# Two graph-network stages on one core: the leaky attention scores are built as a relu part, a mask and a bounds row

## The chip, the cores and the metric

One core of a Trainium2 chip. TensorE (PE) does the matmuls and transposes, VectorE (DVE), ScalarE (ACT) and GpSimd (POOL) the element work, SyncE (SP) issues the DMAs. The metric is the device time of one execution in microseconds, median of three.

## The reference, cut to what matters

There are 16 graphs of 512 nodes with 256 features. Each graph passes three attention layers (attention, layer norm, a 256-1024-256 feed-forward with gelu, layer norm) and then one last attention stage with another softmax axis. The change touches only the scores of the three layers:

```
for l in range(3):
    si = x @ attn_w[l, :d];  sj = x @ attn_w[l, d:]
    scores = si[:, :, None] + sj[:, None, :] + attn_b[l]
    scores = where(scores >= 0, scores, 0.2 * scores)      # leaky
    attn = softmax(where(mask, scores, -inf), axis=-1)
    h = layernorm(x + attn @ x);  x = layernorm(h + gelu(h @ W1 + b1) @ W2 + b2)
x = x + leaky(second attention of relu(layernorm(x)))
```

## The kernel before, in words

Nodes lie in four chunks of 128 (NC = 4). Scores are kept transposed in `probs` (128 x 4 x 512 f32): partition = neighbour j inside chunk j, column = node i. Graphs go in pairs, side 0 and side 1; a pair has six slots (three layers x two sides), and `slots` yields them. In slot n the feed-forward of step n runs on TensorE while the attention of step n+1 (the other side) is prepared and done. Each engine has its instruction order written out by hand; semaphores join them, and nothing is reordered. The first and the last pair are unrolled, the six pairs between run in a hardware loop.

Slots are of four kinds, and the order around the scores differs:

- regular (26 of them: layers 1 and 2 of side 0, layer 1 of side 1, and layer 0 of the first pair). TensorE: up 2, up 3, down 0, `scores_row`, down 1, up 4, down 2, `bound_rows`, up 5, down 3, up 6, `attend_out`.
- layer 0, side 1 of later pairs (7, `late`): as regular, but with the last attention's `final_out` of an older graph between `scores_row` and down 2.
- layer 0, side 0 of later pairs (7, `final` and `late`), and layer 2, side 1 (8, `final`; the last has no attention to prepare): TensorE has `scores_row`, up 5, down 3, `bound_rows`, up 6, down 4, up 7, `attend_out`.

The score chain of a step before the change:

1. `scores_row` (L374): four transposes write s_j as a row over all partitions into PSUM bank `ps_t[0]` (L357).
2. VectorE, `neighbour_max` (L821): scaled copies s_j8 = 0.8 s_j (L824) and s_j2 = 0.2 s_j; four masked row maxima (L827: a PSUM row plus `mask_nat` in SBUF); then small 128x4 operations `high` (L832), `top` (L834), `high` minus `top` (L837), `low` (L838).
3. `bound_rows` (L378): four transposes of `low` into `ps_t[0]`, four of `high` into `ps_t[1]`.
4. ScalarE, `low_row` (L642): copies the low row to SBUF.
5. VectorE, `bounded_scores` (L841): per chunk j max(high row + 0.8 s_j, low row) into `probs` (L856, q_ready). GpSimd adds the transposed mask to chunks 0 and 2 (`mask_scores`, L1161), VectorE to chunks 1 and 3 (L852).
6. ScalarE, `exps` (L646): exp per chunk with bias 0.2 s_j. `attend_out` (L384): 4 x 4 matmuls, each in two passes; the first output chunk waits for each exp in turn.
7. VectorE, `attention_sum` (L862): per output chunk, normalise (L867, L869), statistics (L873). In `final` slots `final_apply` (L945) stands between the chunks.

Other operations named below: the gelu residues gelu_lo (VectorE L902 for f = 1, 3, 4, GpSimd L1158 for the others), the gelus on ScalarE (L666, L674), token dots s_i, s_j on VectorE (L815, L817), the layer's scale and shift on GpSimd (L1134, L1137), `residual_shift` (L1150), `final_add` (L1170), a weight residue in the prologue (L1187), and the last stage's relu on ScalarE (L680). TensorE waits for all of q_ready after `attend_out` before it uses `ps_t` again.

## Time and profile before

| | value |
|---|---|
| time, 3 runs | median 2426.69 us (2425.89 to 2428.95) |
| profiled execution | span 2423.8 us from first to last instruction; the page gives no other time for it |
| VectorE busy | 1850.2 us (76%) |
| ScalarE busy | 1086.6 us (45%) |
| GpSimd busy | 926.1 us (38%) |
| DMA | 22 GB/s mean |
| TensorE clock granted, mean | 0.928 of full speed |

A timeline row gives start, duration, engine, line, operation, out<-in tiles and shapes, and in square brackets the idle time of that engine before it with what ended it. [...]

### The profile page before, as it was taken

How to read it: one execution, taken by the hardware profiler on the slowest of the kernel's cores; microseconds unless marked ns; L12 is line 12 of the kernel's file. 1: busy time of each engine (PE TensorE's matmuls, PEld its weight loads, DVE VectorE, ACT ScalarE, POOL GpSimd, SP SyncE). 2: the span in 40 equal slices, each digit the busy share in tenths (PEclk: the TensorE clock that was granted, in tenths of full speed). 3: DMA queues.
4: the chain of work that ended last, by engine and by line, in shares of the span. 5: the costliest groups of instructions: out<-in, count | busy, mean ns of one | idle time of the engine just before them, and what ended most of it. 6: DMA issues, size and time to landing. Idle time of an engine off the chain costs nothing.

```text
span 2423.8 us, 34901 instructions
## 1 busy us (share of the span) xinstructions
PE 2089.5 (86%) x11649; PEld 1778.6 (73%) x11649; DVE 1850.2 (76%) x4984; ACT 1086.6 (45%) x1668; POOL 926.1 (38%) x658
## 2 busy tenths in 40 slices
PE   3898888988899988999889988899888998889894
PEld 2777677877778766877767776778767786778783
DVE  6777887778787787777878778786788768877755
ACT  3444454434454445534444444544445444544341
POOL 2444433443344343343334333343334334333442
PEclk9899999999999999989999899989989999899997
DMA  4001100001000010000100010000100001000000
GB/s 139 18 18 44 43 4 12 14 18 44 11 18 1 18 44 11 18 1 27 36 10 18 1 53 11 10 18 8 46 10 9 18 18 40 5 13 23 1 1 18
DMA packets 40522, 52.85 MB, mean 22 GB/s; under 512 B 2906, under 2 KB 30852, under 8 KB 40324
## 3 DMA queue, kind: packets, MB, share of 16 engines
q1 hardware_dynamic: 40324, 50.37, 6.5%
q8 instruction: 105, 1.72, 0.3%
q14 instruction: 93, 0.76, 0.1%
HBM read 41.97 MB, written 8.39 MB: 21 GB/s over the span
## 4 chain that ended last, share of the span: by engine, by line
issue 34%; PE 27%; DVE 21%; POOL 15%; ACT 2%; DMA 0%; POOLq 0%; SPq 0%; DVEq 0%; ACTq 0%
PE ps_a L400 8%; PE ps_d L469 7%; PE ps_u L439 6%; POOL gelu_lo L1158 5%; DVE h_last L815 4%; DVE h_last L817 4%; POOL rstd L1125 3%; DVE normed L922 3%; PE ps_a L499 2%; POOL probs L1164 2%; PE ps_t L357 2%; DVE probs L966 2%; POOL normed L1141 1%; POOL x_res L1143 1%; POOL x_res L1150 1%
## 5 line engine op out<-in xcount | busy, mean ns | idle before, releaser
L666 ACT ACTIVATE g_full<-ps_u,vec_col 128x512 f32<-128x512 f32 x384 | 259.2, 687 | 782.5 <-PE ps_u L439 349.6
L469 PE MATMUL ps_d<-w_hi,gelu_hi 128*128 128x256 f32 x1536 | 483.4, 315 | 1.2 <-DVE gelu_lo L902 1.1
L469 PE MATMUL ps_d<-w_lo,gelu_hi 128*128 128x256 f32 x1536 | 458.3, 298 | 0.0
L469 PE MATMUL ps_d<-w_hi,gelu_lo 128*128 128x256 f32 x1536 | 457.6, 298 | 0.0
L1125 POOL TENSOR_TENSOR rstd<-var_eps,minus_half 128x4 f32<-128x4 f32 x128 | 136.9, 1069 | 683.4 <-DVE var_eps L787 683.4
L400 PE MATMUL ps_a<-x_nat,probs 128*128 128x257 f32 x1536 | 365.8, 390 | 32.6 <-DVE normed L869 27.7
L1158 POOL TENSOR_TENSOR gelu_lo<-g_full,gelu_hi 128x512 fp32r<-128x512 f32 x240 | 318.7, 1337 | 171.4 <-ACT gelu_hi L674 161.8
L400 PEld LDWEIGHTS ps_a<-x_nat,probs 128*128 128x128 f32 x1536 | 285.0, 191 | 106.8 <-DVE normed L869 34.1
L469 PEld LDWEIGHTS ps_d<-w_hi,gelu_hi 128*128 128x128 f32 x1536 | 320.7, 209 | 19.1 <-DVE gelu_lo L902 3.8
L469 PEld LDWEIGHTS ps_d<-w_lo,gelu_hi 128*128 128x128 f32 x1536 | 322.4, 210 | 7.0
L469 PEld LDWEIGHTS ps_d<-w_hi,gelu_lo 128*128 128x128 f32 x1536 | 321.5, 209 | 0.0
L1164 POOL TENSOR_TENSOR probs<-probs,mask_t 128x512 f32<-128x512 f32 x96 | 130.5, 1360 | 434.5 <-DVE probs L856 427.7
L439 PE MATMUL ps_u<-h_hi,w_hi 128*128 128x512 f32 x576 | 246.9, 429 | 18.0 <-ACT g_full L666 18.0
L439 PE MATMUL ps_u<-h_lo,w_hi 128*128 128x512 f32 x576 | 233.8, 406 | 0.0
L439 PE MATMUL ps_u<-h_hi,w_lo 128*128 128x512 f32 x576 | 232.5, 404 | 0.0
L674 ACT ACTIVATE gelu_hi<-ps_u,vec_col 128x512 fp32r<-128x512 f32 x336 | 230.0, 685 | 4.4 <-PE ps_d L469 4.4
L499 PE MATMUL ps_a<-wh,probs 128*128 128x256 f32 x512 | 130.3, 412 | 50.9 <-DVE wh L996 30.0
L856 DVE SCALAR_TENSOR_TENSOR probs<-ps_t,s_j,low_sb 128x512 f32<-128x512 f32 x192 | 135.1, 746 | 36.1 <-ACT low_sb L644 35.7
L649 ACT ACTIVATE probs<-probs,s_j 128x512 f32<-128x512 f32 x192 | 131.0, 721 | 61.9 <-POOL probs L1164 61.9
L499 PEld LDWEIGHTS ps_a<-wh,probs 128*128 128x128 f32 x512 | 103.9, 207 | 73.6 <-DVE wh L996 32.6
L439 PEld LDWEIGHTS ps_u<-h_hi,w_hi 128*128 128x128 f32 x576 | 114.9, 199 | 54.5 <-ACT g_full L666 36.5
L357 PE MATMUL ps_t<-ident,s_j 128*128 128x128 f32 x192 | 41.5, 355 | 126.4 <-DVE s_j L817 126.4
(133 smaller groups left out, 4223.8 us busy)
## 6 DMA issues: line engine op xcount, KB each, us to landing
adj_in<-adj_dram SPq DMA_DIRECT2D x64, 256.0 KB, 3.1
x_nat<-x_dram SPq DMA_DIRECT2D x16, 512.0 KB, 4.1
x_res<-x_dram SPq DMA_DIRECT2D x16, 512.0 KB, 4.0
out_dram<-x_res SPq DMA_DIRECT2D x64, 128.0 KB, 1.7
x_res<-L_gnn_W_dram SPq DMA_DIRECT2D x5, 1024.0 KB, 5.6
probs<-L_gnn_W_dram SPq DMA_DIRECT2D x1, 1024.0 KB, 8.9
attn_row<-L_gnn_attn_w_dram SPq DMA_DIRECT2D x1, 768.0 KB
g_row<-L_gnn_g_dram SPq DMA_DIRECT2D x1, 384.0 KB
```

Of the source, the lines that this page charges most:

```text
L400: last = pe.matmul(ps_a[c % 2][:, 0:D + 1], probs[:, j, c * P:(c + 1) * P], x_nat[:, side, j, :], start=(j == 0), stop=(j == NC - 1))
L439: last = pe.matmul(ps_u[f % 2][:, :], w[:, layer, k, lhs], h[:, k, :], start=(i == 0), stop=(i == len(terms) - 1))
L469: last = pe.matmul(ps_d[c // 2][:, cols:cols + D], h[:, r, tok], w[:, layer, f, :], start=False, stop=(f == FC - 1 and i == 2), skip_group ...
L499: last = pe.matmul(ps_a[c % 2][:, 0:D], probs[:, j, c * P:(c + 1) * P], wh[:, j, 0:D], start=(j == 0), stop=(j == NC - 1))
L649: act.activation(probs[:, j, :], probs[:, j, :], ACT.Exp, bias=s_j2[:, j:j + 1]).then_inc(p_ready.sem, 1)
L666: full = act.activation(g_full[:, f % 2, :], ps_u[f % 2][:, :], ACT.Gelu, bias=b1_col[:, layer, f:f + 1])
L674: act.activation(gelu_hi[:, f % RING, :], ps_u[f % 2][:, :], ACT.Gelu, bias=b1_col[:, layer, f:f + 1]).then_inc(gelu_done.sem, 1)
L815: dve.tensor_tensor_reduce(junk[:, 2 * c * D:(2 * c + 1) * D], source(c), row_i, 1.0, init_i, ALU.mult, ALU.add, to_i[:, c:c + 1])
L856: dve.scalar_tensor_tensor(out=probs[:, j, :], in0=ps_t[1][:, :], scalar=s_j8[:, j:j + 1], in1=low_sb[:, :], op0=ALU.add, op1=ALU.max).the ...
L1125: pool.tensor_tensor(rstd[:, :], var_eps[:, :], minus_half[:, :], ALU.pow).then_inc(done.sem, 1)
L1158: pool.tensor_tensor(gelu_lo[:, f % RING, :], g_full[:, f % 2, :], gelu_hi[:, f % RING, :].bitcast(F32), ALU.subtract).then_inc(lo_done[0] ...
L1164: pool.tensor_tensor(probs[:, j, :], probs[:, j, :], mask_t[:, side, j, :], ALU.add).then_inc(q_masked[0].sem, 1)
```

## The change

TensorE writes two rows at once, s_j into `ps_t[0]` and s_i into `ps_t[1]`. ScalarE makes relu(0.8 s_i + 0.8 s_j) per chunk into `probs` (before the fourth gelu in regular slots, behind it in the others). GpSimd adds the mask to all four chunks. VectorE finds `low` as before, without the second bound, TensorE turns only `low` into a row, and VectorE adds that PSUM row to each masked chunk. `low_row` and the VectorE masks are gone.

```diff
@@ semaphores
+        si_bc = sem("si_bc")
-        rows_bc = sem("rows_bc", 2)
-        low_ready = sem("low_ready")
+        rows_bc = sem("rows_bc")
+        sj_scaled = sem("sj_scaled")
+        relu_ready = sem("relu_ready", NC)
+        relu_masked = sem("relu_masked", NC)
-        q_masked = [sem("q_masked0", NC // 2), sem("q_masked1", NC // 2)]
@@ tensor: scores_row, bound_rows
                 columns_to_rows(ps_t[0], s_j).then_inc(sj_bc.sem, 1)
+                columns_to_rows(ps_t[1], s_i).then_inc(si_bc.sem, 1)
...
                 columns_to_rows(ps_t[0], low).then_inc(rows_bc.sem, 1)
-                columns_to_rows(ps_t[1], high).then_inc(rows_bc.sem, 1)
@@ scalar
-            def low_row(n):
-                act.wait_ge(rows_bc.sem, rows_bc.at(n, 1))
-                act.activation(low_sb[:, :], ps_t[0][:, :], ACT.Copy).then_inc(low_ready.sem, 1)
+            def score_relu(n, graph_before=None):
+                act.wait_ge(sj_scaled.sem, sj_scaled.at(n))
+                act.wait_ge(si_bc.sem, si_bc.at(n))
+                if begun(agg_done.at(n - 1)):
+                    act.wait_ge(agg_done.sem, agg_done.at(n - 1))
+                if graph_before is not None:
+                    act.wait_ge(o_done.sem, o_done.at(graph_before))
+                for j in range(NC):
+                    act.activation(probs[:, j, :], ps_t[1][:, :], ACT.Relu, bias=s_j8[:, j:j + 1],
+                                   scale=1.0 - SLOPE).then_inc(relu_ready.sem, 1)
@@ exps
-                    act.wait_ge(q_masked[j % 2].sem, q_masked[j % 2].at(n, j // 2 + 1))
+                    act.wait_ge(q_ready.sem, q_ready.at(n, j + 1))
@@ scalar prologue
-            low_row(0)
+            act.wait_ge(w_low.sem, w_low.at(0))
+            score_relu(0)
@@ scalar slot
                     gelu(n, layer, 3)
+                    early = final is None and late is None
+                    if early:
+                        score_relu(n + 1)
                     if first and n + 2 < len(weight_loads):
                         high_part(n + 2)
                     gelu(n, layer, 4)
...
+                    if attend and not early:
+                        score_relu(n + 1, late)
                     if final is not None:
                         gelu(n, layer, 5)
                     if attend:
-                        low_row(n + 1)
                         exps(n + 1)
@@ vector: neighbour_max
+                dve.tensor_scalar(s_j8[:, :], s_j[:, :], 1.0 - SLOPE, None, ALU.mult).then_inc(sj_scaled.sem, 1)
                 dve.wait_ge(sj_bc.sem, sj_bc.at(n))
-                dve.tensor_scalar(s_j8[:, :], s_j[:, :], 1.0 - SLOPE, None, ALU.mult)
...
-                dve.tensor_tensor(high[:, :], s_i[:, :], top[:, :], ALU.subtract)
@@ vector: bounded_scores, now
+                dve.wait_ge(rows_bc.sem, rows_bc.at(n))
+                for j in range(NC):
+                    dve.wait_ge(relu_masked.sem, relu_masked.at(n, j + 1))
+                    dve.tensor_tensor(probs[:, j, :], ps_t[0][:, :], probs[:, j, :], ALU.add).then_inc(q_ready.sem, 1)
@@ vector prologue (the two waits moved to scalar)
-            dve.wait_ge(w_high.sem, w_high.at(0))
-            dve.wait_ge(w_low.sem, w_low.at(0))
@@ gpsimd: mask_scores
-                for j in range(0, NC, 2):
-                    pool.wait_ge(q_ready.sem, q_ready.at(n, j + 1))
+                for j in range(NC):
+                    pool.wait_ge(relu_ready.sem, relu_ready.at(n, j + 1))
                     pool.tensor_tensor(probs[:, j, :], probs[:, j, :], mask_t[:, side, j, :],
-                                       ALU.add).then_inc(q_masked[0].sem, 1)
+                                       ALU.add).then_inc(relu_masked.sem, 1)
```

## Rows read from the trace of the kernel before

**Rows 1.** The page: busy time of each engine.

```profile
PE 2089.5 (86%) x11649; PEld 1778.6 (73%) x11649; DVE 1850.2 (76%) x4984; ACT 1086.6 (45%) x1668; POOL 926.1 (38%) x658
```

**Rows 2.** Waits by releaser, whole span: total us, times, longest.

```profile
PE ps_t L357 <- DVE s_j L817: 126.4, 40, 9.1
...
PEld ps_a L400 <- ACT probs L649: 29.4, 90, 0.7
```

**Rows 3.** Groups by line and shape: busy us, mean ns, idle before.

```profile
L666 ACT ACTIVATE g_full<-ps_u,vec_col 128x512 f32<-128x512 f32 x384 | 259.2, 687 | 782.5 <-PE ps_u L439 349.6 <-DVE gelu_lo L902 216.9 <-PE ps_u L429 130.2
...
L827 DVE CUSTOM_DVE_ANT_0 h_last<-ps_t,mask_nat 128x512 bf16<-128x512 f32 x192 | 120.9, 687 | 0.0
```

**Rows 4.** Timeline of a regular slot, TensorE, VectorE and ScalarE.

```profile
792.64 0.65 PE L357 MATMUL ps_t<-ident,s_j 128*128 128x128 f32 x4 [1.90 <-DVE s_j L817]
...
799.30 0.60 PE L357 MATMUL ps_t<-ident,low 128*128 128x128 f32 x4
...
804.36 3.50 PE L400 MATMUL ps_a<-x_nat,probs 128*128 128x257 f32 x14
...
796.04 0.16 DVE L832 TENSOR_TENSOR high<-s_i,s_max 128x4 f32<-128x4 f32 x1
...
806.60 0.17 DVE L867 RECIPROCAL r_sum<-ps_a 128x1 f32<-128x1 f32 x1 [1.61 <-PE ps_a L400]
...
808.34 0.17 DVE L867 RECIPROCAL r_sum<-ps_a 128x1 f32<-128x1 f32 x1 [0.59 <-PE ps_a L400]
...
798.20 0.69 ACT L666 ACTIVATE g_full<-ps_u,vec_col 128x512 f32<-128x512 f32 x1 [3.49 <-PE ps_u L439]
...
804.47 1.34 ACT L649 ACTIVATE probs<-probs,s_j 128x512 f32<-128x512 f32 x2 [0.30 <-POOL probs L1164]
```

**Rows 5.** Timeline, places where VectorE and GpSimd run together; first the mask alone.

```profile
1053.92 1.17 POOL L1164 TENSOR_TENSOR probs<-probs,mask_t 128x512 f32<-128x512 f32 x1 [11.99 <-DVE probs L856]
...
21.88 4.53 POOL L1187 TENSOR_TENSOR w_lo<-probs,w_hi 128x2048 fp32r<-128x2048 f32 x1 [8.28 <-ACT w_hi L699]
...
23.07 0.69 DVE L827 CUSTOM_DVE_ANT_0 h_last<-ps_t,mask_nat 128x512 bf16<-128x512 f32 x1
...
24.41 2.02 DVE L832 TENSOR_TENSOR high<-s_i,s_max 128x4 f32<-128x4 f32 x1
...
784.17 2.36 POOL L1134 TENSOR_TENSOR x_nat<-normed,g_row 128x1024 f32<-128x1024 f32 x1 [0.74 <-DVE normed L922]
786.61 2.24 POOL L1137 TENSOR_TENSOR x_nat<-x_nat,beta_row 128x1024 f32<-128x1024 f32 x1
...
784.13 2.69 DVE L815 CUSTOM_DVE_ANT_0 h_last<-normed,attn_row,bias_col 128x256 bf16<-128x256 f32 x1
...
786.75 2.38 DVE L817 CUSTOM_DVE_ANT_0 h_last<-normed,attn_row,bias_col 128x256 bf16<-128x256 f32 x1
```

**Rows 6.** Timeline of a layer 0, side 0 slot (final and late).

```profile
369.04 0.74 POOL L1170 TENSOR_TENSOR x_res<-x_res,o_tmp 128x256 f32<-128x256 f32 x1 [2.14 <-DVE o_tmp L1008]
...
372.25 0.65 PE L357 MATMUL ps_t<-ident,low 128*128 128x128 f32 x4 [1.01 <-DVE low L838]
...
385.00 1.35 PE L400 MATMUL ps_a<-x_nat,probs 128*128 128x257 f32 x5 [1.49 <-DVE normed L869]
```

**Rows 7.** Timeline of a layer 2, side 1 slot (final).

```profile
891.76 0.16 DVE L832 TENSOR_TENSOR high<-s_i,s_max 128x4 f32<-128x4 f32 x1
...
893.52 0.60 PE L357 MATMUL ps_t<-ident,low 128*128 128x128 f32 x4
...
902.47 2.63 DVE L945 TENSOR_SCALAR wh<-x_res,mean,rstd 128x256 f32<-128x256 f32 x2
```

**Rows 8.** Timeline of a layer 0, side 1 slot (late).

```profile
1009.23 1.10 POOL L1170 TENSOR_TENSOR x_res<-x_res,o_tmp 128x256 f32<-128x256 f32 x1 [1.00 <-DVE o_tmp L1008]
...
1014.68 1.34 ACT L649 ACTIVATE probs<-probs,s_j 128x512 f32<-128x512 f32 x2 [0.30 <-POOL probs L1164]
```

**Rows 9.** One stretch: us, busy per engine (x instructions), clock, DMA, GB/s.

```profile
794.04:797.46 3.42, 3.42 (x15) 3.05 (x14) 3.12 (x13) 0.67 (x2) 0.00 (x0) 0.51 0.00 0
```

More of the change, by code:

```diff
@@ L836, in neighbour_max, with bounded_scores @@
                 dve.wait_ge(row_chain.sem, row_chain.at(n, 2))
-                dve.tensor_tensor(high[:, :], s_i[:, :], top[:, :], ALU.subtract)
                 dve.scalar_tensor_tensor(out=low[:, :], in0=s_i[:, :], scalar=SLOPE, in1=top[:, :],
                                          op0=ALU.mult, op1=ALU.subtract).then_inc(row_chain.sem, 1)
-            def bounded_scores(n, side, graph_before=None):
-                dve.wait_ge(low_ready.sem, low_ready.at(n))
+            def bounded_scores(n):
                 dve.wait_ge(rows_bc.sem, rows_bc.at(n))
-                if begun(agg_done.at(n - 1)):
-                    dve.wait_ge(agg_done.sem, agg_done.at(n - 1))
-                if graph_before is not None:
-                    dve.wait_ge(o_done.sem, o_done.at(graph_before))
-                def masked(j):
-                    dve.wait_ge(q_ready.sem, q_ready.at(n, j + 1))
-                    dve.tensor_tensor(probs[:, j, :], probs[:, j, :], mask_t[:, side, j, :],
-                                      ALU.add).then_inc(q_masked[1].sem, 1)
-                for j in range(NC):
-                    dve.scalar_tensor_tensor(out=probs[:, j, :], in0=ps_t[1][:, :], scalar=s_j8[:, j:j + 1],
-                                             in1=low_sb[:, :], op0=ALU.add, op1=ALU.max).then_inc(q_ready.sem, 1)
-                    if j >= 2 and j % 2 == 0:
-                        masked(j - 1)
-                masked(NC - 1)
+                for j in range(NC):
+                    dve.wait_ge(relu_masked.sem, relu_masked.at(n, j + 1))
+                    dve.tensor_tensor(probs[:, j, :], ps_t[0][:, :], probs[:, j, :], ALU.add).then_inc(q_ready.sem, 1)
             def attention_sum(n, side, final=None, prepare=None):
@@ L1029, in _ @@
                                           scalar=minus_row[:, 0:1], in1=b2_two, op0=ALU.mult, op1=ALU.add))
-            dve.wait_ge(w_high.sem, w_high.at(0))
-            dve.wait_ge(w_low.sem, w_low.at(0))
-            bounded_scores(0, 0)
+            bounded_scores(0)
             for l in range(1, LAYERS):
@@ L1087, in pair_body @@
                     if attend:
-                        bounded_scores(n + 1, other, late)
+                        bounded_scores(n + 1)
                     if layer == LAST and side == 0:
```

## The prediction

> **What bounds the kernel now.** I read the page first. TensorE is busy for 86% of the span, VectorE 76%, ScalarE 45%, GpSimd 38% [rows 1]: work moved off VectorE saves time only where TensorE waits for it. Then the waits by releaser: of the steps' score chain TensorE waits mostly for the token dots s_j (126.4 us in 40 waits), which the change does not touch; for the exps the weight loads wait 29.4 us in 90 waits [rows 2]. So I went to the timeline of one slot of each kind, because what the change is worth is decided by where TensorE stands when `low`, and when the exps, are ready.
>
> A regular slot [rows 4]: TensorE starts the s_j row at 792.64 after 1.90 idle, then has work without a gap; it takes up the low row at 799.30, the high row behind it, and attention at 804.36. The last two exps run from 804.47 to 805.81, later than attention begins. Fourteen matmul passes begin within 3.12 us (3.50 less a pass of 0.38), where 13 at the pace of an undisturbed chunk (8 passes in the 1.74 us between the chunks' reciprocals, 806.60 and 808.34) would take 2.83. So the exps cost TensorE 0.3 us in a regular slot, and that is all that a shorter score chain can win there. From 48 steps the weight loads' 29.4 us give 0.6 each as the upper end.
>
> **Part by part.**
>
> *Relu on ScalarE.* Four activations from PSUM with a bias column. A gelu of that shape is 687 ns [rows 3], and two exps in a row make 1.34 [rows 4], 0.67 apart; I take 0.62 apart, so 2.5 us for four, bounds 2.4 to 2.8. In a regular slot ScalarE idles 3.49 us before the fourth gelu at 798.20, from 794.71: the relus fill a hole and end at 797.2. Cost nothing; without that cover, up to 2.5 us. In the first pair's four slots that load weights the 1.9 us weight copy stands in the same hole: the fourth gelu and `low` come late, I put +0.3 each, +1.2.
>
> *Masks on GpSimd.* One is 1.17 us alone [rows 5]. In a regular slot they run 795.4 to 800.1, one behind another (GpSimd idles 11.99 us before its first mask [rows 5]). Before them in its queue are only works long done, except in late slots (below).
>
> *What they do to VectorE.* This step decides. L832 at 24.41 met the GpSimd operation 21.88 to 26.41 and took 2.02 us, to 26.43, in place of 0.16; its inputs both lie in SBUF. L815 (784.13, two SBUF inputs) met the one of 784.17 to 786.53 and took 2.69; L817 after it met the next (786.61 to 788.85) and took 2.38. L827 at 23.07, PSUM and SBUF, ran 0.69 inside the first of them, its usual 0.687 [rows 3, 5]. So: a VectorE operation with two SBUF inputs ends only when the GpSimd operation in progress has ended, each of a series pays anew, and one with a PSUM input pays nothing. The row maxima and the new adds are free then. But L832, L834 and L838 each depend on the one before by a semaphore, all read two SBUF columns, and now run beside the masks. In the regular slot L832 is issued at 796.04 [rows 4], inside mask 0 (to 796.5); L834 waits for mask 1 (797.7), L838 for mask 2 (798.9), the gelu residue L902 for mask 3 and ends at 800.6. `low` comes 2.2 us later than before. TensorE arrives at 799.30 plus the s_i row (0.4), 799.7: 0.8 spare, covered. The residue is wanted by down 3, which stands behind the low row and up 5: at 801.5, covered by 0.9.
>
> [...]
>
> *Adds on VectorE.* Shape 128x512, PSUM and SBUF: L827 bounds it at 687 ns above; started 0.61 apart. In the regular slot they start at 801.3 (behind the second L902), the exps at 802.0, and end at 804.8, 1.0 earlier than before. TensorE then waits no more: -0.3. I take -0.25 over all 26 regular slots (in the unrolled pairs it is less, bounds 0 and -0.6): -6.5.
>
> *Rows on TensorE.* One row moves from behind down 2 to before down 1: four transposes of 0.60 us with their latency, 0.4 of pace, before as after [rows 4]. Behind a waited s_j row its place can be partly free; where the clock is at its lower level there it can cost double. Bounds -0.2 and +0.4 a slot; I take 0.
>
> *Layer 2, side 1 (7 slots).* L832 is issued at 891.76, TensorE takes the low row at 893.52 [rows 7]: 1.8 us between, in place of 3.3. By that timeline the relus start about 889.6, behind the s_i row; the masks end at 891.5, 892.7, 893.9, 895.05; L838 is the third to wait: 895.05. TensorE would be there at 894.0, stalls 1.0 and begins attention 1.2 us later (899.8 for 898.58). What follows is bound by VectorE's L945, blocked by the gelu residues on GpSimd (2.63 us for two [rows 7]); these come 0.7 earlier with the exps. Whether the first L945 is issued before or behind the end of residue 5 (902.93 against 902.9, by the chains from 895.05) decides between -0.7 and +1.6. I take +0.5: +3.5.
>
> *Layer 0, side 0 (7 slots).* GpSimd's last `final_add` ends at 369.78 [rows 6], masks end at 371.0, 372.1, 373.3, 374.5; L832 is issued some 0.7 before TensorE gets `low` (372.25), so in mask 1, and the third wait is for mask 3: `low` is there at 374.5 and not at 372.2. TensorE, which idled 1.01 us here, idles 2.9, and attention starts at 379.3, 1.95 late. It does not all stay: the third wait, at 385.00 for normed [rows 6], was for VectorE, whose L945 chain then runs 0.3 us earlier than before. [...] Between -0.3 and +1.4 I take +0.8: +5.6.
>
> *Layer 0, side 1 (7 slots).* Now four masks follow `final_add`, which starts at 1009.23 and ends at 1010.33 [rows 8]; the residue L902 holds the path to 1010.9. Masks to 1012.0, 1013.2, 1014.4, 1015.6; last add 1016.3, last exp 1017.0, where it was 1016.02 [rows 8]. TensorE is in attention since 1014.3 and waits: +0.9, bounds +0.3 and +1.3. Sum +6.3.
>
> *Prologue.* The weights' residue frees `probs` at 26.41 [rows 5]; relus from 26.5, masks to 31.9, exps done 33.2 for 34.4, and the next 5 us weight residue begins 1.1 earlier: -1.2, bounds 0 and -1.5.
>
> **Sum:** -6.5 + 1.2 + 3.5 + 5.6 + 6.3 - 1.2 = +8.9 us. It is made on a span of 2423.8, with the median 2426.69 lying 2.9 above it; the same difference added to the median gives 2435.6, so 2436.
>
> **The rivals.**
>
> *A. Small operations slip through (faster).* The three small operations are 128x4 and short; if they get in as a mask ends and pay once, or the relus are late enough, `low` comes less than 1 us later and TensorE never waits. For it: L832 is the only small operation with a row; against it: the two large ones in a row, which paid twice [rows 5]. It decides if L838 ends before TensorE arrives in the two final kinds (894.0 and 371.6). Then regular slots give 26 x -0.3 = -7.8, layer 2, side 1 some -1.0 x 7, layer 0, side 0 -1.6 x 7 (0.8 for the exps, 0.8 for L945's chain), late +6.3, prologue -1.2: -20.9, 2406 us. 0.13.
>
> *B. `low` is late, but final slots get it back (slightly faster).* L945 is issued on the good side: 7 x -0.7 and 7 x -0.3 in place of +0.5 and +0.8. Sum -7.2: 2419.5. The coincidence of 0.03 us speaks neither way. 0.20.
>
> *C. Everything on the wrong side (slower).* L945 blocked by `residual_shift` as well (+1.6 x 7), half clock in layer 0, side 0 (+1.5 x 7), late +6.3, and in the regular slots one mask more ahead of L838, 26 x 0.2: +33, 2459 us. For it: in the slots whose s_j row runs at half clock L832 comes 0.45 later, next to a mask's end. 0.15.
>
> *D. It does not do what it says*: the relu could need its own table load, 1.28 us twice a step, +60 us. Against it: the relus of `final_h` stand between gelus already, and the timeline has no load there. 0.02.
>
> **How the numbers follow.** Forecast 0.50, with its own range 2430 to 2443 (a term each way). Clock stretches move with every shift of a slot: in the trace equal slots differ by up to 1 us. The range 2412 to 2450 holds the forecast, B and near half of C; left out are A, most of C and D, 2 in 10. A measurement of this kernel tells a change from none at about 0.2%, 4.9 us. Slower: forecast 0.36 of its 0.50, C and D 0.16, so 0.52; faster: A 0.13, B 0.16, so 0.29; same: the rest, 0.19.
>
> **What would show it.** Right: L832, L834 and L838 with durations near 0.5, 1.0 and 1.0 us in most slots, and L902 behind them over 1 us; TensorE's wait for L838 grown from 8 to about 14 or more waits, some 25 us; its wait for exps gone in regular slots and grown in late ones; L827 and the new adds at 0.69. Wrong: L838 as short as now (A), a wait for L838 in regular slots too (C), ACT_TABLE_LOAD counts up (D), or the relu behind the fourth gelu's start, so that up 6 waits for ScalarE. The prediction fails if the L945 chain gives more back than I allow, for that is half of its sign.

## The result, and the profile after

The kernel after takes 2446.29 us (median of 4 runs, 2439.83 to 2453.37) against 2426.41 (2425.89 to 2428.95) for the kernel before on the same chip: ratio 1.0082, 95% interval 1.0056 to 1.0108. It is slower. The profiled execution is one of the long ones: 2453.37 us, span 2451.6, mean granted clock 0.910 (before: span 2423.8, 0.928); where a size matters, a second profile of the same kernel ("again", span 2437.5) is given beside it.

The page's busy times of the kernel after, answering to [rows 1]:

```profile
PE 2118.1 (86%) x11649; PEld 1822.4 (74%) x11649; DVE 1857.5 (76%) x4840; ACT 1163.8 (47%) x1812; POOL 1029.4 (42%) x754
```

TensorE has the same 11649 matmuls and is busy 28.6 us longer; span less busy is 333.5 us, before 334.3. So TensorE as a whole does not idle longer: it runs longer at its lower clock, for some 441 us in place of 349 (the clock records of both traces hold the values 1.0 and 0.5 alone, so 2 x (1 - 0.910) x 2451.6 and 2 x (1 - 0.928) x 2423.8). Where it idles has changed, and that is what the waits by releaser show (us, times, longest), answering to [rows 2]; first the kernel before, then the kernel after:

```profile
PE ps_t L371 <- DVE mask_nat L798: 28.4, 25, 4.9
...
PE ps_a L400 <- DVE normed L869: 27.7, 16, 6.3
...
PE ps_t L357 <- DVE low L838: 12.4, 8, 5.4
```

```profile
PE ps_t L359 <- DVE s_j L832: 124.2, 41, 10.5
...
PE ps_a L402 <- DVE normed L869: 45.9, 15, 6.2
...
PE ps_t L359 <- DVE low L852: 28.5, 15, 4.5
...
PEld ps_a L402 <- ACT probs L659: 15.7, 24, 0.8
...
PE ps_t L373 <- DVE mask_nat L813: 9.0, 6, 4.5
```

The wait of the weight loads for exps fell from 29.4 us to 15.7. TensorE's wait for `low` rose from 12.4 us in 8 waits to 28.5 in 15, its wait between output chunks (normed) from 27.7 in 16 to 45.9 in 15. The wait of the mask transposes (mask_nat) fell from 28.4 us to 9.0.

A regular slot, timeline of VectorE, GpSimd, ScalarE and TensorE, answering to [rows 4]:

```profile
806.32 0.22 DVE L847 TENSOR_TENSOR high<-s_i,s_max 128x4 f32<-128x4 f32 x1
806.57 1.08 DVE L849 SCALAR_TENSOR_TENSOR top<-high 128x4 f32<-128x4 f32 x1
807.68 1.09 DVE L852 SCALAR_TENSOR_TENSOR low<-s_i,top 128x4 f32<-128x4 f32 x1
...
810.87 2.47 DVE L860 TENSOR_TENSOR probs<-ps_t,probs 128x512 f32<-128x512 f32 x4
...
805.34 5.05 POOL L1162 TENSOR_TENSOR probs<-probs,mask_t 128x512 f32<-128x512 f32 x4 [5.20 <-ACT probs L653]
...
804.58 2.42 ACT L653 ACTIVATE probs<-ps_t,s_j 128x512 f32<-128x512 f32 x4
...
811.58 2.56 ACT L659 ACTIVATE probs<-probs,s_j 128x512 f32<-128x512 f32 x4 [0.29 <-DVE probs L860]
...
809.83 0.60 PE L359 MATMUL ps_t<-ident,low 128*128 128x128 f32 x4
...
814.42 5.81 PE L402 MATMUL ps_a<-x_nat,probs 128*128 128x257 f32 x26
```

The three small operations end where masks end (806.54, 807.65, 808.77); the second and third take 1.08 and 1.09 us, where L832 took 0.16 before [rows 4]. Such a longer duration, with its end at that of a GpSimd operation, is what "held" means below. `low` is late but TensorE takes it up without idling, and the exps are done at 814.14, before attention begins.

Layer 0, side 0, answering to [rows 6]: TensorE's low row and attention, and two stretches (columns as in [rows 9]), the first from the s_j row to the low row, the second from there to attention:

```profile
671.68 1.11 PE L359 MATMUL ps_t<-ident,low 128*128 128x128 f32 x4 [2.85 <-DVE low L852]
...
679.05 1.25 PE L402 MATMUL ps_a<-x_nat,probs 128*128 128x257 f32 x5
```
```profile
665.01:671.68 6.67, 3.82 (x27) 3.37 (x26) 6.34 (x16) 4.86 (x7) 5.24 (x5) 0.93 0.13 42
671.68:679.05 7.37, 7.37 (x28) 6.53 (x29) 5.06 (x15) 5.11 (x7) 1.42 (x2) 0.60 0.00 1
```

An idle time of 2.85 us, then a granted clock of 0.60: the work from the low row to attention, 5.07 us before on the mean of the six loop slots, takes 7.37 here (6.25 on the mean of the six).

Layer 2, side 1, first the kernel before between its output chunks, then the kernel after, answering to [rows 7]:

```profile
898.58 5.68 PE L400 MATMUL ps_a<-x_nat,probs 128*128 128x257 f32 x24
905.75 2.01 PE L400 MATMUL ps_a<-x_nat,probs 128*128 128x257 f32 x8 [1.48 <-DVE normed L869]
...
902.40 2.54 POOL L1158 TENSOR_TENSOR gelu_lo<-g_full,gelu_hi 128x512 fp32r<-128x512 f32 x2
904.90 2.40 POOL L1150 TENSOR_TENSOR x_res<-x_res,beta_row 128x1024 f32<-128x1024 f32 x1
```
```profile
908.89 5.38 PE L402 MATMUL ps_a<-x_nat,probs 128*128 128x257 f32 x24
916.37 3.69 PE L402 MATMUL ps_a<-x_nat,probs 128*128 128x257 f32 x8 [2.10 <-DVE normed L869]
...
911.89 3.83 DVE L945 TENSOR_SCALAR wh<-x_res,mean,rstd 128x256 f32<-128x256 f32 x2
...
910.72 2.50 POOL L1156 TENSOR_TENSOR gelu_lo<-g_full,gelu_hi 128x512 fp32r<-128x512 f32 x2
913.18 2.39 POOL L1148 TENSOR_TENSOR x_res<-x_res,beta_row 128x1024 f32<-128x1024 f32 x1
```
```profile
916.37:920.06 3.69, 3.69 (x10) 2.85 (x11) 2.13 (x6) 0.00 (x0) 0.00 (x0) 0.54 0.00 0
```

GpSimd's residues began 3.82 us after attention before (902.40 less 898.58) and begin 1.83 after it now. So the first L945 pair, 2.63 us before, takes 3.83: its second half is held until `residual_shift` ends at 915.57. The idle time grows by 0.62, but the eight passes behind it then take 3.69 us at a clock of 0.54 for 2.01 at full clock.

Layer 2, side 0, where the prediction has no step: `prepare_masks` (L809 to L813) stands between the output chunks and meets the same GpSimd operations.

```profile
855.08 5.38 PE L402 MATMUL ps_a<-x_nat,probs 128*128 128x257 f32 x24
864.17 2.73 PE L402 MATMUL ps_a<-x_nat,probs 128*128 128x257 f32 x8 [3.72 <-DVE normed L869]
...
858.15 1.42 DVE L809 TENSOR_SCALAR mask_nat<-adj_in 128x512 bf16<-128x512 int32 x1
859.49 1.28 DVE L810 TENSOR_SCALAR diag_nat<-adj_in 128x128 bf16<-128x128 int32 x1
860.70 2.44 DVE L811 TENSOR_TENSOR adj_self<-adj_in,ident 128x128 f32<-128x128 int32 x1
...
858.02 2.67 POOL L1156 TENSOR_TENSOR gelu_lo<-g_full,gelu_hi 128x512 fp32r<-128x512 f32 x2 [6.41 <-ACT gelu_hi L684]
860.65 2.33 POOL L1148 TENSOR_TENSOR x_res<-x_res,beta_row 128x1024 f32<-128x1024 f32 x1
```

The late slot, layer 0, side 1, answering to [rows 8]: each exp waits for the next add, and TensorE for the exps.

```profile
1027.71 0.72 ACT L659 ACTIVATE probs<-probs,s_j 128x512 f32<-128x512 f32 x1 [0.40 <-DVE probs L860]
1028.83 0.72 ACT L659 ACTIVATE probs<-probs,s_j 128x512 f32<-128x512 f32 x1 [0.39 <-DVE probs L860]
...
1028.49 0.70 PE L402 MATMUL ps_a<-x_nat,probs 128*128 128x257 f32 x2 [0.42 <-ACT probs L659]
1029.60 2.66 PE L402 MATMUL ps_a<-x_nat,probs 128*128 128x257 f32 x11 [0.41 <-ACT probs L659]
```

**Where the difference arises.** The distance from one slot's s_j row to the next's, kernel less the kernel before, summed over the six loop slots of a kind (us, worked out from the starts of the s_j rows; for layer 2, side 1 the first six slots, that of the unrolled first pair among them; a slot's attention counts with it, "again" is a second profile of the kernel after, the other columns are the experiments below):

| slot | predicted | after | again | freed | moved | freed+moved | held | split |
|---|---|---|---|---|---|---|---|---|
| layer 2, side 1 | +3.0 | +18.8 | +12.4 | +14.9 | +3.4 | -3.9 | +8.3 | +0.8 |
| layer 0, side 0 | +4.8 | +6.0 | +3.4 | -12.2 | +1.3 | -12.7 | -3.5 | -6.4 |
| layer 0, side 1 | +5.4 | +7.5 | +5.2 | +5.9 | +5.9 | +8.8 | +8.3 | +6.7 |
| three regular kinds | -4.5 | -0.2 | -2.4 | -8.3 | -0.3 | -5.8 | -17.7 | -23.4 |

The column "after" adds up to 32.1 us, the spans differ by 27.8: 4.0 us are gained behind the last s_j row, and 0.4 ahead of step 1's.

### The profile page after: what moved, and what is told of

Read it like the earlier page. It is cut to its first block, busy times and chain, and to the rows that moved or that the text cites. A ratio compares the mean times of both kernels' runs of the same rounds, so it can differ in the third digit from the quotient of the medians.

```text
span 2451.6 us, 35270 instructions
## 1 busy us (share of the span) xinstructions
PE 2118.1 (86%) x11649; PEld 1822.4 (74%) x11649; DVE 1857.5 (76%) x4840; ACT 1163.8 (47%) x1812; POOL 1029.4 (42%) x754
## 3 DMA queue, kind: packets, MB, share of 16 engines
q8 instruction: 105, 1.72, 0.3%
## 4 chain that ended last, share of the span: by engine, by line
PE 32%; DVE 30%; issue 24%; POOL 11%; ACT 2%; DMA 0%; POOLq 0%; SPq 0%; ACTq 0%; DVEq 0%
PE ps_a L402 10%; PE ps_d L471 8%; PE ps_u L441 7%; DVE h_last L830 5%; DVE h_last L832 5%; POOL rstd L1123 3%; POOL gelu_lo L1156 3%; DVE normed L922 3%; PE ps_t L359 3%; PE ps_a L501 2%; POOL probs L1162 2%; DVE probs L966 2%; DVE h_last L842 1%; DVE wh L945 1%; DVE diag_nat L810 1%
## 5 line engine op out<-in xcount | busy, mean ns | idle before, releaser
L471 PE MATMUL ps_d<-w_lo,gelu_hi 128*128 128x256 f32 x1536 | 464.2, 302 | 0.0
L402 PE MATMUL ps_a<-x_nat,probs 128*128 128x257 f32 x1536 | 371.6, 398 | 54.6 <-DVE normed L869 45.9
L402 PEld LDWEIGHTS ps_a<-x_nat,probs 128*128 128x128 f32 x1536 | 298.9, 197 | 116.8 <-DVE normed L869 53.0
L471 PEld LDWEIGHTS ps_d<-w_hi,gelu_hi 128*128 128x128 f32 x1536 | 326.2, 212 | 14.7 <-issue 3.1
L471 PEld LDWEIGHTS ps_d<-w_hi,gelu_lo 128*128 128x128 f32 x1536 | 327.1, 213 | 0.0
L1162 POOL TENSOR_TENSOR probs<-probs,mask_t 128x512 f32<-128x512 f32 x192 | 237.4, 1268 | 189.2 <-ACT probs L653 189.1
L653 ACT ACTIVATE probs<-ps_t,s_j 128x512 f32<-128x512 f32 x192 | 116.3, 691 | 182.7 <-PE ps_a L501 64.5
L501 PE MATMUL ps_a<-wh,probs 128*128 128x256 f32 x512 | 138.8, 434 | 49.5 <-DVE wh L996 26.8
L501 PEld LDWEIGHTS ps_a<-wh,probs 128*128 128x128 f32 x512 | 110.8, 220 | 73.7 <-DVE wh L996 28.9
L867 DVE RECIPROCAL r_sum<-ps_a 128x1 f32<-128x1 f32 x192 | 32.2, 168 | 159.3 <-PE ps_a L402 158.0
```

Source lines behind the costliest of these rows:

```text
L402: last = pe.matmul(ps_a[c % 2][:, 0:D + 1], probs[:, j, c * P:(c + 1) * P], x_nat[:, side, j, :], start=(j == 0), stop=(j == NC - 1))
L471: last = pe.matmul(ps_d[c // 2][:, cols:cols + D], h[:, r, tok], w[:, layer, f, :], start=False, stop=(f == FC - 1 and i == 2), skip_group ...
L501: last = pe.matmul(ps_a[c % 2][:, 0:D], probs[:, j, c * P:(c + 1) * P], wh[:, j, 0:D], start=(j == 0), stop=(j == NC - 1))
L1162: pool.tensor_tensor(probs[:, j, :], probs[:, j, :], mask_t[:, side, j, :], ALU.add).then_inc(relu_masked.sem, 1)
```

## Experiments

All ratios are to the kernel before on the same chip, with their 95% interval; they are not the quotients of the medians, which lie up to 0.0026 higher or 0.0019 lower (0.9946 for the held masks, where the ratio is 0.9920). The table at the end has TensorE's times.

**The kernel after once more**, without an edit.

> The changed kernel once more, beside the others of this job. Its four runs so far lie in two groups, 2440 and 2453 us, with a mean granted clock of 0.917 and 0.909; idle time of TensorE over the steps is the same as before the change (0.0 us difference), stretches at the lower clock are 102 us longer. Clock theory: runs fall in groups again, between 2438 and 2454, and the time goes with the granted clock, about 13 us for 0.008. Stall theory (a fixed loss at each late bounds row): one value within 3 us. Both: median 2440 to 2452.

Measured 2447.55 us (2432.01 to 2455.33), ratio 1.0116 (1.0098 to 1.0133). Granted clocks of its six runs are 0.906 (2455.3 and 2455.3 us) to 0.917 (2432.0 and 2439.2), so the single value of the stall theory is out; they form no two groups, and reach below the clock theory's 2438. Twenty us (2446.29 less 2426.41) to 28 (0.0116 of 2424.03) is the size to explain.

**The small operations freed.** `high` reads two SBUF columns, one as its tensor and one as its scalar operand, and writes to PSUM; `top` reads PSUM, and `low` one operand from PSUM and one from SBUF.

```diff
+        high_p = ps_t[0][:, 0:NC]; top_p = ps_t[0][:, NC:2 * NC]
-                dve.tensor_tensor(high, s_i, s_max, ALU.add)
+                for c in range(NC):
+                    last = dve.tensor_scalar(high_p[:, c:c + 1], s_max[:, c:c + 1], s_i[:, c:c + 1], None, ALU.add)
-                dve.scalar_tensor_tensor(out=top, in0=high, scalar=SLOPE, in1=high, op0=ALU.mult, op1=ALU.max)
+                dve.tensor_scalar(top_p, high_p, 0.0, 1.0 - SLOPE, ALU.max, ALU.mult)
-                dve.scalar_tensor_tensor(out=low, in0=s_i, scalar=SLOPE, in1=top, ...)
+                dve.scalar_tensor_tensor(out=low, in0=s_max, scalar=-SLOPE, in1=top_p, ...)
```

> The small operations between the row maxima and low are rewritten so that none reads two SBUF tensors: four 128x1 tensor_scalar adds into spare columns of the s_j row in PSUM, relu there, then low from one SBUF and one PSUM input (the same value by other algebra). Masks, relus and adds are unchanged. Theory 1 (late low): L838's successor ends 4.3 to 4.5 us after the s_j row's start in all slots in place of 6.2 to 6.6, TensorE's wait for low shrinks from 28.5 to about 10 us, the half-clock stretch behind it in layer 0, side 0 slots goes; 15 to 25 us less than the changed kernel: 2420 to 2432. Theory 2 (VectorE blocked between the attention chunks by residual_shift and the gelu residues): the wait for normed (45.9 us) stays and the time falls by less than 8 us: 2438 to 2446. The late slots (layer 0, side 1) keep their +1.3 in both.

Measured 2415.07 us, ratio 0.9955 (0.9940 to 0.9969): 32 us less than the kernel after, where Theory 1 allowed 15 to 25. Groups by line (busy us, mean ns, idle) of this kernel's `top` and `low`, then its waits:

```profile
L853 DVE TENSOR_SCALAR ps_t<-ps_t 128x4 f32<-128x4 f32 x48 | 8.2, 171 | 1.6
...
L855 DVE SCALAR_TENSOR_TENSOR low<-s_max,ps_t 128x4 f32<-128x4 f32 x48 | 7.5, 157 | 1.6
```
```profile
PE ps_a L404 <- DVE normed L872: 45.9, 21, 5.9
...
PE ps_t L361 <- DVE low L855: 9.3, 8, 2.9
```

With a PSUM operand they are not held beside the same masks; in the kernel after the two take 932 and 930 ns on the mean of 48. The 192 column additions that make `high` here take 209 to 223 ns each, though 139 begin inside a mask, so they are not held either. The wait for `low` falls to 9.3 us and layer 0, side 0 gains 18.2 (+6.0 to -12.2). The wait between chunks is untouched, and the loss in layer 2, side 1 stays (+14.9, between the +18.8 and +12.4 of the two profiles of the kernel after): that is another cause.

**The masks held until `low` is done.**

```diff
             def mask_scores(n, side):
+                pool.wait_ge(row_chain.sem, row_chain.at(n))
```

> The changed kernel with one wait more: GpSimd begins the masks only when low is done (a wait on row_chain ahead of mask_scores), so the small operations run beside no mask. low is early again, 4.3 to 4.5 after the s_j row's start, but the last mask ends about 4.8 us behind it. Theory 1: in layer 0, side 0 and layer 2, side 1 TensorE no longer waits for low; there the exps end at low + 4.9 + 1.4 = 6.3, some 1 to 1.5 us after attention starts: a gain of 5 to 15 us on the changed kernel, 2430 to 2442. Theory 2: no gain or a loss, 2444 to 2452, since the exps come later and with them everything on GpSimd.

Measured 2410.93 us (4 runs, 2396.71 to 2417.92), ratio 0.9920 (0.9893 to 0.9946), well below the 2430 to 2442 of Theory 1. Masks after the small operations cure the late `low` (wait 8.0 us) without changing VectorE's code. Both edits that free `low` by different means gain over 30 us. Not all of this one is from `low`: the exps come later too, and with them the residues, so that in layer 2, side 1 `residual_shift` holds the third L945 (1.38 us) and not the second (2.43 in the kernel after).

**`residual_shift` moved**, on GpSimd from before the rstd of the attention norm to behind the residue of gelu 7.

```diff
-                    if layer == LAST: residual_shift(pair, side)
                     if attend: inverse_root(ln1_chain, n + 1, ln1_rstd)
                     gelu_rest(n, 7)
+                    if layer == LAST: residual_shift(pair, side)
```

> The changed kernel with residual_shift moved on GpSimd from before the layer norm's root to behind the last gelu residue (gelu_rest 7) of its slot, nothing else. Theory 2: TensorE's wait for normed falls from 45.9 by 7 x 1.9 in layer 2, side 1 and 7 x 2 to 4 in layer 2, side 0, and the time by 8 to 15 us: 2431 to 2440. Theory 1: the wait in layer 2, side 0 was given back in the next slot anyway (its s_j wait shrank), low stays late at 6.2 to 6.6, and the time falls by 0 to 8 us.

Measured 2428.47 us, ratio 1.0011 (0.9998 to 1.0024): 19 less than the kernel after, above the 8 to 15 of Theory 2. Its L945 and attention in layer 2, side 1, and its waits:

```profile
902.47 1.80 DVE L945 TENSOR_SCALAR wh<-x_res,mean,rstd 128x256 f32<-128x256 f32 x2
...
899.46 7.46 PE L402 MATMUL ps_a<-x_nat,probs 128*128 128x257 f32 x32
```
```profile
PE ps_t L411 <- DVE normed L885: 33.5, 22, 2.2
PE ps_a L402 <- DVE normed L869: 15.9, 9, 5.8
```

No gap between the chunks here and no passes at the lower clock behind one; layer 2, side 1 falls from +18.8 and +12.4 to +3.4. But the wait for the attention norm's fold (L885) rises from 15.0 to 33.5: the shift has been pushed on to that.

**Both together.**

> The kernel after with both earlier edits: the small operations read one operand from PSUM, and residual_shift stands behind the gelu residue of group 7 on GpSimd. Alone the first took 32 us off the kernel after (ratio to before 0.9955), the second 19 us (1.0011). Theory 1 (two separate causes: a late low, and VectorE's operations between the output chunks held by residual_shift): the savings add, 51 us less than the kernel after, about 2396 us, ratio 0.985 to 0.990; TensorE's wait for normed below 20 us and for low below 12. Rival (both edits save by the same thing, the moment at which the half-clock stretches come): the second adds nothing once the first is made, 2410 to 2420 us, ratio 0.993 to 0.998, and TensorE's idle time falls without the span.

Measured 2402.12 us, ratio 0.9901 (0.9886 to 0.9917): 45 less than the kernel after in the earlier comparison, where the two alone gave 32 and 19. They add up, less 6, within what Theory 1 allowed: two causes, and together they are more than the whole loss.

**The same move in three other kernels**: in the kernel before, in the one with held masks, and (below) in the one with split masks.

> The kernel before with residual_shift behind the gelu residue of group 7 on GpSimd, nothing else. Theory 1 (the change itself created the collision, since exps that end earlier bring the residues and residual_shift forward onto prepare_masks and L945): before, residual_shift met few of them; the kernel gains at most the 1.8 us that chunks 2 and 3 wait in layer 2, side 1, times 8, half of it kept: 0 to -7 us, ratio 0.997 to 1.000. Rival (the collision was always there, and the edit is a saving of its own that has nothing to do with the change): -15 to -19 us as in the kernel after, ratio 0.992 to 0.994.

> The kernel after with GpSimd's masks held until VectorE has finished low (and high, top), and residual_shift behind the gelu residue of group 7. The hold alone gave a ratio to before of 0.992. Theory 1: the collision of residual_shift with the operations between the chunks is the same as in the kernel after, so 10 to 19 us more come off: ratio 0.984 to 0.988, some 2390 us; layer 2, both sides, get shorter. Rival (what the hold gave was already the same thing, since the exps end later by 0.5 to 1 us and residual_shift with them): ratio 0.990 to 0.993.

Measured 1.0018 (1.0004 to 1.0033) for the kernel before with it, and 0.9969 (0.9959 to 0.9980) for held masks with it, 0.5% worse than held masks alone. No theory's figures on record for these two are met: the move is no gain of its own, nor does its gain carry over. With held masks layer 2, side 1 gained 7.7 us and the slots behind layer 2, side 0's fold lost 9.2. In the kernel before the wait between the chunks stays (27.7 to 27.0 us) while the one at the fold grows (23.9 to 38.2): there, as with held masks, `residual_shift` had met only the third L945. Only where it had met the second, as in the kernel after and the freed one, does the move pay.

**The masks split as before**: GpSimd adds those of chunks 0 and 2, VectorE those of 1 and 3 between its adds.

```diff
+                    if j % 2 == 1:
+                        dve.wait_ge(relu_ready.sem, relu_ready.at(n, j + 1))
+                        dve.tensor_tensor(probs[:, j, :], probs[:, j, :], mask_t[:, side, j, :], ALU.add)
                     dve.tensor_tensor(probs[:, j, :], ps_t[0][:, :], probs[:, j, :], ALU.add)
@@ mask_scores
-                for j in range(NC):
+                for j in range(0, NC, 2):
```

> The kernel after with the masks of chunks 1 and 3 on VectorE again, as in the kernel before, between its adds; GpSimd adds those of chunks 0 and 2. Theory 1 (low is late because each small operation waits for one mask of GpSimd): with two masks in place of four the third small operation finds none, low comes 2.4 us earlier at most than in the kernel after, and in late slots the last exp 1.2 us earlier; two masks of 0.7 us come back on VectorE, which in regular slots fit behind the adds: 10 to 25 us less than the kernel after, ratio to before 0.998 to 1.004. Rival (what costs is the earlier end of the exps, which brings the residues onto the work between the chunks): the exps end only 0.5 us later than in the kernel after, and the ratio stays 1.006 to 1.011.

Measured 2400.22 us (2398.43 to 2400.46, 4 runs), ratio 0.9888 (0.9874 to 0.9903): 47 less than the kernel after in the earlier comparison, more than either theory gave. Its groups, and its layer 2, side 1:

```profile
L849 DVE SCALAR_TENSOR_TENSOR top<-high 128x4 f32<-128x4 f32 x48 | 37.5, 782 | 1.7
...
L852 DVE SCALAR_TENSOR_TENSOR low<-s_i,top 128x4 f32<-128x4 f32 x48 | 7.8, 163 | 1.7
```
```profile
1186.29 5.38 PE L402 MATMUL ps_a<-x_nat,probs 128*128 128x257 f32 x24
1192.90 2.01 PE L402 MATMUL ps_a<-x_nat,probs 128*128 128x257 f32 x8 [1.24 <-DVE normed L873]
...
1189.63 2.63 DVE L949 TENSOR_SCALAR wh<-x_res,mean,rstd 128x256 f32<-128x256 f32 x2
...
1189.57 2.54 POOL L1160 TENSOR_TENSOR gelu_lo<-g_full,gelu_hi 128x512 fp32r<-128x512 f32 x2
```

`top` still meets the second mask, `low` (163 ns) meets none. And the exps come a little later, so that the residues begin 3.28 us after attention (1189.57 less 1186.29; 1.83 in the kernel after) and L945 takes 2.63 again, as before the change. Both causes are gone with one edit, while the relus stay on ScalarE. It has the lowest ratio of all versions that beat both kernels, though freed and moved (0.9901) and split and freed (0.9896) lie inside its interval. Not all of the gain is explained: by the table of slots the two slot kinds with a named stall, layer 2, side 1 and layer 0, side 0, give 30 us of it, and the regular kinds 23, of which layer 2, side 0 (wait between the chunks 3.7 us to 0.4) is 7.5; layer 1 gives the other 16, though TensorE waits no less there (on side 0 0.3 us a slot less for `low`, 1.3 more for the next s_j row). TensorE is at its lower clock for some 293 us here, for 441 in the kernel after; what of the change sets that in layer 1 is not shown.

**Three ways on from the split kernel.**

The late slots turned round: VectorE takes chunks 0 and 2, GpSimd 1 and 3:

> The kernel with the masks split, but in the seven late slots (layer 0, side 1) VectorE masks chunks 0 and 2 and GpSimd chunks 1 and 3. In the split kernel's late slots VectorE idles 1.06 us for GpSimd's first mask, then its own mask of chunk 1 is held inside (1.03 us for 0.69), and TensorE stalls 1.78 us a slot in its first output chunk. Theory 1: VectorE starts its first mask 1 us before GpSimd ends one, the exps come 1 to 1.5 us earlier, the stall of 1.78 falls below 0.7: -7 to -10 us against the split kernel, ratio to before 0.985 to 0.987. Rival (time in this slot is given back, since the next slot waits for the token dots in any case): 0 to -2 us, ratio 0.988 to 0.989.

Measured 0.9909 (0.9891 to 0.9926), not better. VectorE's first mask, issued while GpSimd has one in hand, is held 1.65 us; TensorE's stall per late slot falls from 1.78 to 1.27 only, and the 4.1 us won in six of those slots are lost again behind them (the regular kinds stand at -17.8 for -23.4), with some 29 us more at the lower clock over the whole (mean clock 0.933 for 0.939). Theory 1 falls; the rival has the mechanism, that the time is given back, but the ratio lies above its 0.989 too.

The small operations freed as well:

> The kernel with the masks split and also the small operations reading one operand from PSUM. In the split kernel low already comes before TensorE asks for it (TensorE's wait for low is 12.6 us in 9 waits, as before the change). Theory 1 (the small operations cost only through TensorE's wait for low): nothing more to win in regular slots, at most 0.5 us in each of the 14 final slots; 0 to -5 us, ratio 0.987 to 0.989. Rival (an earlier low brings the exps, the residues and residual_shift forward, onto the work between the chunks of layer 2): as in the kernel where they were freed alone, the wait between the chunks of layer 2, side 0 grows from 0.6 to 4 us: +3 to +15 us, ratio 0.990 to 0.995.

Measured 0.9896 (0.9876 to 0.9916): no difference to the split kernel, as Theory 1 has it. TensorE's wait for `low` falls by 3.3 us, and nothing of that can be told from the noise.

`residual_shift` moved as well:

> The kernel with the masks split and residual_shift behind the gelu residue of group 7. In the split kernel the exps end 0.7 us later than in the kernel after, and chunks of layer 2, side 0 wait 0.6 us and not 4.4, of side 1 1.5 and not 3.75. Theory 1 (residual_shift costs only where it meets the operations between the chunks, which here it hardly does): -4 to +4 us, ratio 0.987 to 0.991. Rival (moved behind group 7 it meets the fold of the attention norm, L889, in each layer 2 slot, which is what made the kernel with held masks slower by it): +5 to +12 us, ratio 0.991 to 0.994.

Measured 0.9980 (0.9968 to 0.9992): 0.9% worse, beyond the rival's bound. The attention norm's fold in the same slot of layer 2, side 0, first in the split kernel, then in this one:

```profile
1149.31 2.32 DVE L889 TENSOR_SCALAR normed<-normed,mean,rstd 128x256 f32<-128x256 f32 x4 [1.13 <-POOL rstd L1127]
```
```profile
1150.45 4.34 DVE L889 TENSOR_SCALAR normed<-normed,mean,rstd 128x256 f32<-128x256 f32 x4 [1.14 <-POOL rstd L1127]
...
1151.61 2.39 POOL L1152 TENSOR_TENSOR x_res<-x_res,beta_row 128x1024 f32<-128x1024 f32 x1
```

The fold is so held in all 14 layer 2 slots (4.35 us for 2.32), but TensorE waits for it in the seven of side 0 alone: 3.15 us for 1.31, 13 us in all, as the wait for the fold shows (24.8 to 37.2). Some 22 us are measured (0.9980 less 0.9888 of 2423); TensorE's busy time grew by 23.5. So Theory 1, that the moved shift costs nothing, falls.

Turned and freed together:

> The kernel with the late slots turned round, and the small operations reading one operand from PSUM: both candidates for a version that beats all. Theory 1: the two are independent, the ratio is that of the turned kernel times that of the freed split kernel over that of the split kernel, 0.984 to 0.987. Rival (the freed operations only bring collisions): 3 to 15 us above the turned kernel.

Measured 0.9915 (0.9894 to 0.9935), no better than either, and between the ranges of the two theories.

| kernel | ratio | span | TensorE busy | span less busy | waits of TensorE: low | between chunks | fold |
|---|---|---|---|---|---|---|---|
| before | 1 | 2423.8 | 2089.5 | 334.3 | 12.4 | 27.7 | 23.9 |
| after | 1.0082 | 2451.6 | 2118.1 | 333.5 | 28.5 | 45.9 | 15.0 |
| after again | 1.0116 | 2437.5 | 2108.8 | 328.7 | 34.7 | 43.4 | 13.7 |
| freed | 0.9955 | 2411.4 | 2089.7 | 321.7 | 9.3 | 45.9 | 11.5 |
| held | 0.9920 | 2416.2 | 2088.7 | 327.5 | 8.0 | 44.8 | 16.1 |
| moved | 1.0011 | 2428.0 | 2100.9 | 327.1 | 35.7 | 15.9 | 33.5 |
| freed, moved | 0.9901 | 2400.2 | 2073.2 | 327.0 | 9.3 | 17.5 | 37.1 |
| before, moved | 1.0018 | 2429.3 | 2091.4 | 337.9 | 12.5 | 27.0 | 38.2 |
| held, moved | 0.9969 | 2420.4 | 2094.5 | 325.9 | 7.9 | 35.6 | 35.7 |
| split | 0.9888 | 2398.5 | 2071.3 | 327.2 | 12.6 | 21.7 | 24.8 |
| split, freed | 0.9896 | 2397.6 | 2070.3 | 327.3 | 9.3 | 20.6 | 24.0 |
| split, moved | 0.9980 | 2417.8 | 2094.8 | 323.0 | 11.5 | 22.4 | 37.2 |
| split, turned | 0.9909 | 2402.3 | 2077.5 | 324.8 | 11.8 | 21.7 | 24.3 |
| split, turned, freed | 0.9915 | 2402.4 | 2084.8 | 317.6 | 9.3 | 20.5 | 22.1 |

## Why the prediction was right, and where it was not

The forecast was 2436 us, slower with 0.52; 2446 is slower and inside the range of 2412 to 2450, but outside the forecast's own 2430 to 2443. It lies nearly as close to rival C (2459), whose `residual_shift` on L945 came, as to the forecast. Point by point:

- *Relu on ScalarE*: right. Four take 2.42 us (2.5 said) and lie in the idle time; the counts of table loads (62, 47, 15) are those of before, so rival D is out.
- *Small operations held by masks*: right, in kind and size. 0.22, 1.08 and 1.09 us in the slot shown, 0.22, 1.08 and 1.08 at the median of 48, said 0.5, 1.0, 1.0. Rival A is out. Two signs came otherwise: the residue L902 behind `low` takes 0.68 us in every regular loop slot, for over 1 said, since the last mask waits for it (1.69 us in the slot shown) and not it for the mask (in the second profile it takes 1.72 in 3 of the 18); and TensorE does wait for `low`, 0.9 to 1.0 us, in 3 of the 18 regular loop slots (7 of 18 in the second profile), which had been named as a sign of rival C. Once an operand lies in PSUM none is waited for: in the freed kernel `top` and `low` take 171 and 157 ns beside the same masks.
- *Adds*: 2.47 us for four, the exps end before attention. The stall of 0.34 us per loop slot is gone, for 0.25 said. Right for layer 1 (-3.5 and -7.0 us over its 12 loop slots, -3.0 said), but not for the three regular kinds together (-0.2 and -2.4, -4.5 said), since layer 2, side 0 lost 0.6 and 0.8 a slot (below).
- *Layer 0, side 0*: right in kind: idle time 2.85 us (2.9 said), a stretch at the lower clock behind it, part given back between the chunks. The size, +6.0 and +3.4 us over six slots for +4.8, is in part luck: attention begins 3.5 and 3.0 us later (1.95 said) and is then 2.4 us shorter (7.24 for 9.69 on the mean), its wait of 1.49 us between the chunks gone, where the term gave back 1.15. The +1.4 up to which the term was taken, for a stretch at the lower clock, was the author's estimate, and no run shows it; in its place TensorE was at its lower clock between the low row and attention in four of the six loop slots, which took 6.07 to 7.41 us there, and 4.63 in the two without it (second profile: 5.95 to 7.43, and 4.63 and 4.64). The freed kernel shows what the late `low` costs altogether: 16 to 18 us here.
- *Layer 0, side 1*: right, +7.5 and +5.2 for +5.4.
- *Layer 2, side 1*: the step that was mis-sized. It took +0.5 a slot between -0.7 and +1.6; measured are +3.1 and +2.1. That L945 decides was named (whether it is issued before or behind a residue's end), and the bad branch came; that the residues come 2 us earlier against attention was in its times too (0.7 earlier, attention 1.2 later). But TensorE hardly waits for `low` there, 0.12 us for 1.0 said, and attention begins 0.4 us later, not 1.2. And two things were missing. The first L945, issued 0.05 us before residue 6 began, was held through all of it, so that the second met `residual_shift`, which stood only in rival C. And the price was reckoned in idle time alone, which grew by 0.62, where the stretch at a clock of 0.54 behind it cost 1.7 more. Over its seven slots the loss is 18.7 and 13.2 us, 10 to 15 more than the term of 3.5, and that is the whole distance from 2436 to 2446; the kernel with the shift moved takes most of it away.
- *Layer 2, side 0*: missed. The slot was counted as regular. TensorE waits 3.7 us between its chunks where before it did not; but `prepare_masks` is done earlier, so its wait in the mask transposes falls by 2.8 us a slot (2.78 to 0.01) and that for the fold by 1.1 (1.30 to 0.22), while the wait for the next s_j row stays (5.3 to 5.2). So +0.6 and +0.8 a slot remain where -0.25 was said.
- *Prologue*: the term of -1.2 did not come. The first step's exps end at 34.60 us for 34.38 before, 33.2 said. The 4.0 us (3.2 in the second profile) gained behind the last s_j row had no term; no run here sets them apart.
- *The sum's form*: it was made in idle time, with lost clock in one place, the +1.4 of layer 0, side 0. TensorE's idle time in fact did not rise: its busy time grew by 28.6 us where the span grew by 27.8. All 14 profiles say the same: span less busy lies within 317.6 and 337.9, while busy goes from 2070 to 2118. Why a given stretch falls where it does is left open: no run here sets it apart.

## What to carry to other kernels

Before work is moved to GpSimd, list every VectorE operation with both inputs in SBUF that will then lie beside it (`top` and `low` took 1.08 us at the median here, for 0.16), every TENSOR_SCALAR from SBUF to SBUF with them (L945 and L885 were held, up to 2.43 and 1.47 us for 0.40 and 0.41, though they read a single tensor), and also those that lie beside GpSimd's *later* work, which a shorter chain brings forward: much of what was lost here came from operations that the change did not touch. Give the small operations on a critical chain one PSUM operand (171 and 157 ns beside the masks), or share the moved work between the engines, as the split kernel does (`low` 163 ns). Price a new stall at its idle time plus the slower passes that were seen behind one (layer 2, side 1: 0.62 us more idle, then 3.69 us at a clock of 0.54 for 2.01 at full clock), and compare TensorE's busy time, not only its waits.

## What the chip showed

- A 128x4 operation with two SBUF inputs ends 0.02 us after the GpSimd operation that it met, a 128x256 L945 0.15, a 128x512 mask 0.55; when not held, such operations take 0.16, 0.40 and 0.69 us in all, and with an input in PSUM the 128x4 ones take 0.16 to 0.17 beside masks, the 128x512 adds 0.68 to 0.69.
- Not only two inputs count. Issued inside a residue, a mask or `residual_shift`, 0.05 us or more from both ends, L945 and the fold L885 (TENSOR_SCALAR, one SBUF tensor, SBUF output) were held in 17 of 19 and 15 of 15 cases in the kernel after (medians 1.49 and 1.35 us, 0.40 and 0.41 free), the same operation from PSUM (L922) in none of 141 (0.54), and BATCH_NORM_STATS2 from SBUF (L873) in none of 57 (0.43).
- The hold turns on hundredths of a microsecond: the first L945 was issued 0.06 us after residue 5 began (before the change) and was held 1.35 us, to its end; issued 0.05 us before residue 6 began (after), it was held 1.47, to that one's end, and the second began inside `residual_shift`. In the regular slot shown the residue L902, issued 0.02 us before the last mask, went first, and the mask took 1.69.
- GpSimd's masks can be held by VectorE too: 1.27 us on the mean of 192 in the kernel after, with up to 1.92, where most take the 1.17 of one alone [rows 5].
- Six runs of one kernel spread over 23 us (2432 to 2455), with clocks from 0.917 to 0.906; the split kernel's four over 2 us, at 0.934 to 0.939.
